# Attention's rows split on GpSimd instead of VectorE, and one group of transposes ahead of the output projection

## The chip, the cores and the metric

The kernel runs on one core of a Trainium2 chip. The metric is the device time of one execution in microseconds (us), the median of several runs. TensorE (PE; its weight loads are listed apart as PEld), VectorE (DVE), ScalarE (ACT), GpSimd (POOL) and SyncE (SP) each run their own list of instructions in order and wait for each other through semaphores.

## The reference, cut to what matters

64 sequences of 128 tokens go through one layer of width 256: an embedding with a low-rank addition, a layer norm and causal attention with 16 heads of 16, then a second norm and a feed-forward block with experts. The change is in the attention part:

```
h = W[x] + 2.0 * (A[x] @ B)                     # 64 x 128 x 256
xn = layernorm(h)
q, k, v = (xn @ Wq.T, xn @ Wk.T, xn @ Wv.T)     # 16 heads of 16
attn = softmax(mask(q @ k.T / 4), -1) @ v       # 64 x 128 x 256
h = h + attn @ Wo.T
h = h + ffn(layernorm(h))
```

## The kernel before, in words

The attention block comes first and takes about half of the time; the expert block follows and is the same in both kernels. Sequences are worked on in pairs, 32 of them. The function `body(i)` is written once for each engine and unrolled over the pairs; in it `a` = 2i is the first sequence of the pair and `b` = 2i+1 the second. The order in which the calls stand in `body` is the order of that engine's instructions. Nothing else schedules the work; semaphores (`wait_ge`, `then_inc`) tie the five lists together.

Products are made in a rounded 32-bit format in three passes (`PASSES`), so each operand of a product is needed as a high half (rounded) and a low half (the value less its high half). Which engine makes which half matters here:

- TensorE in one round: for `a` it turns the probabilities (`turn_probs`, four groups of four heads), makes scores of `b` (`scores(b, 1, 0)`), turns the next pair's normed rows (`turn_x`, line 349), projects the attention rows of the sequence before to the output (`project_out(before)`, line 433), projects keys and queries of the next pair (`project_k`, `project_q`, line 358), turns the reciprocals of the softmax's sums (`turn_recip`, line 411) and sums the values (`attend`, lines 419 and 424). Then the same for `b`, with `scores(b + 1, 0, 0)`, `turn_a` (line 332), `project_out(a)`, `project_v` (line 379), `scores(b + 1, 0, 1)` and `lora` (line 340).
- VectorE masks the scores and takes each row's maximum (`mask_scores`, line 535), copies the odd groups of turned probabilities (`copy_turned`, line 609), inverts the sums (`invert_sums`, line 543), makes the low halves (`low_x` line 616, `low_q` line 623, `low_k` line 631, `low_a` line 568), embeds and norms the next rows (`embed`, `average`, `norm`, lines 577 to 599), divides the attention rows (`norm_attention`, lines 553 and 555) and splits them (`split_attention`, lines 560 and 562: a rounded copy, then a subtraction, 128x256 each).
- ScalarE makes the exponents (`exponents`, line 725, each followed by a read of the sum), copies the even groups of turned probabilities (line 732) and makes high halves (`high_x` line 754, `high_q`, `high_k`, `high_a`).
- GpSimd, once per round: splits a piece of the expert weights (`split_piece`, lines 292 and 294, 128x288 each), takes the norm's power (`root`, line 286), and gathers the embedding rows of a later pair (`gather`: one small copy and four indirect DMAs).

Four semaphores carry the part that is changed: `attn_normed` (the divided rows `attn` are there), `attn_hi` and `attn_lo` (the halves `attn_r` are there; `project_out` waits for `attn_lo`), and `out_done` (the projection has read `attn_r`).

Of the kernel before, what the change touches and what calls it, by code (L numbers as in the profile page):

```python
# [16 lines left out]
ALU = mybir.AluOpType  # L17
ACT = mybir.ActivationFunctionType
AX_X = mybir.AxisListType.X
F32 = mybir.dt.float32  # L20
# [62 lines left out]
def need(eng, sem, count):  # L83

    if not isinstance(count, int) or count > 0:
        eng.wait_ge(sem, count)
# [85 lines left out]
def attention_block(nc, ctx, h, ffn_hi, ffn_lo, ident, ln, idx_d, emb_d, lora_a_d, lora_b_d, attn_w_d, ffn_w_d,  # L172
# [43 lines left out]
    attn = sb("attn", [P, KC * P])  # L216
# [50 lines left out]
    @block.gpsimd  # L267
    def _(pool):
        def gather(pair):

            need(pool, embedded, 2 * pair)
            nc.gpsimd.tensor_copy(idx_pair[:], idx[:, bass.ds(2 * pair, 2)]).then_inc(idx_copied, 1)  # L272
            need_before(pool, idx_in, 16, (idx_copied, pair + 1))
            for s in range(2):
                at = bass.IndirectOffsetOnAxis(ap=idx_pair[:, s:s + 1], axis=0)
                nc.gpsimd.indirect_dma_start(out=a_rows[:, s, 0:RANK], out_offset=None, in_=lora_a_d,  # L276
                                             in_offset=at).then_inc(a_in, 16)
            for s in range(2):
                at = bass.IndirectOffsetOnAxis(ap=idx_pair[:, s:s + 1], axis=0)
                nc.gpsimd.indirect_dma_start(out=emb_rows[:, s, :], out_offset=None, in_=emb_d,  # L280
                                             in_offset=at).then_inc(rows_in, 16)

        def root(pair):

            pool.wait_ge(eps_added, pair + 1)
            nc.gpsimd.tensor_tensor(rstd[:], var_eps[:], minus_half[:], ALU.pow).then_inc(rstd_ready, 1)  # L286

        def split_piece(i):

            at = bass.ds(i * PIECE, PIECE)  # L290
            pool.wait_ge(piece_in, 16 * (i + 1))
            nc.gpsimd.tensor_copy(ffn_hi[:, at], piece[:]).then_inc(piece_hi, 1)
            pool.wait_ge(piece_hi, i + 1)
            nc.gpsimd.tensor_tensor(ffn_lo[:, at], piece[:], ffn_hi[:, at].bitcast(F32),
                                    ALU.subtract).then_inc(piece_lo, 1)

        nc.gpsimd.memset(xn[:, 0, :], 0.0).then_inc(zeros_set, 1)
        nc.gpsimd.memset(a_rows, 0.0).then_inc(zeros_set, 1)
        nc.gpsimd.memset(minus_half[:], -0.5).then_inc(zeros_set, 1)
        nc.gpsimd.memset(v_wide[:], 0.0).then_inc(zeros_set, 1)  # L300
        nc.gpsimd.memset(recip[:], 0.0).then_inc(zeros_set, 1)
        pool.wait_ge(zeros_set, 5)
        pool.wait_ge(idx_in, 16)
        gather(0)
        root(0)
        gather(1)
        root(1)
        gather(2)

        def body(i, roots=True, gathers=True):  # L310
            split_piece(i)
            if roots:
                root(i + 2)
            if gathers:
                gather(i + 3)

        body(0)
        for i in range(1, PAIRS - 3):
            body(i)
        body(PAIRS - 3, gathers=False)  # L320
        body(PAIRS - 2, roots=False, gathers=False)
        body(PAIRS - 1, roots=False, gathers=False)
        nc.gpsimd.memset(ln["minus_half"][:], -0.5).then_inc(ln["half_set"], 1)
        pool.wait_ge(ln["half_set"], 1)
        ln_root(nc, pool, ln, 0)

    @block.tensor
    def _(pe):
# [15 lines left out]
        def turn_x(pair):  # L344
            pe.wait_ge(normed, 2 * pair + 2)
            need(pe, v_out, pair)
            for s in range(2):
                for k in range(KC):
                    mm = nc.tensor.transpose(misc_ps[:, (2 * k + s) * P:(2 * k + s + 1) * P],
                                             xn[:, s, k * P:(k + 1) * P], ident[:])  # L350
            mm.then_inc(x_turned, 1)
# [109 lines left out]
        def body(i, first=False, following=True, after=True):  # L461

            a, b, before = 2 * i, 2 * i + 1, 2 * i - 1
            need(pe, turn_even_out, 4 * i)
            turn_probs(a, 0)
            if following:
                pe.wait_ge(embedded, 2 * i + 4)
            else:
                pe.wait_ge(turn_odd_out, 4 * i)
            turn_probs(a, 1)  # L470
            scores(b, 1, 0)
            if following:
                turn_x(i + 1)
            if not first:
                project_out(before)
            pe.wait_ge(turn_even_out, 2 * a + 1)
            turn_probs(a, 2)
            if following:
                project_k(i + 1)
            pe.wait_ge(turn_odd_out, 2 * a + 1)  # L480
            turn_probs(a, 3)
            if first:
                pe.wait_ge(a_out, 2)
            turn_recip(a)
            scores(b, 1, 1)
            if following:
                project_q(i + 1)
            attend(a, 0)

            if following:  # L490
                pe.wait_ge(q_hi, i + 2)
                pe.wait_ge(q_lo, i + 2)
            else:
                pe.wait_ge(turn_even_out, 2 * a + 2)
            turn_probs(b, 0)
            pe.wait_ge(turn_odd_out, 2 * a + 2)
            turn_probs(b, 1)
            if following:
                qk_read(i + 1)
                scores(b + 1, 0, 0)  # L500
            if after:
                pe.wait_ge(attn_normed, a + 1)
                turn_a(i + 2)
            project_out(a)
            if following:
                project_v(i + 1)
            pe.wait_ge(turn_even_out, 2 * b + 1)
            turn_probs(b, 2)
            pe.wait_ge(turn_odd_out, 2 * b + 1)
            turn_probs(b, 3)  # L510
            if after:
                pe.wait_ge(a_out, i + 3)
            turn_recip(b)
            if following:
                scores(b + 1, 0, 1)
            if after:
                lora(i + 2)
            attend(b, 1)
# [9 lines left out]
    def _(dve):  # L528
# [21 lines left out]
        def norm_attention(n):  # L550

            dve.wait_ge(attn_done, n + 1)
            nc.vector.tensor_copy(recip_rows[:], attn_ps[:, D:2 * D]).then_inc(recip_rows_out, 1)
            dve.wait_ge(recip_rows_out, n + 1)
            nc.vector.tensor_tensor(attn[:], attn_ps[:, 0:D], recip_rows[:], ALU.mult).then_inc(attn_normed, 1)

        def split_attention(n):
            dve.wait_ge(attn_normed, n + 1)
            need(dve, out_done, n)
            nc.vector.tensor_copy(attn_r[:, 0, :], attn[:]).then_inc(attn_hi, 1)  # L560
            dve.wait_ge(attn_hi, n + 1)
            nc.vector.tensor_tensor(attn_r[:, 1, :], attn[:], attn_r[:, 0, :].bitcast(F32),
                                    ALU.subtract).then_inc(attn_lo, 1)

        def low_a(pair):
            dve.wait_ge(a_hi, pair + 1)
# [98 lines left out]
        def body(i, first=False, following=True, after=True):  # L665
            a, b, before = 2 * i, 2 * i + 1, 2 * i - 1
            if following:
                low_x(i + 1)
            copy_turned(a, 1)
            mask_scores(b, 0)  # L670
            if not first:
                add_attention(before)
            invert_sums(a)
            mask_scores(b, 1)
            copy_turned(a, 3)
            turn_recip(a)
            mask_scores(b, 2, 3)
            if following:
                low_q(i + 1)
                low_k(i + 1)  # L680
            else:
                dve.wait_ge(added, SEQS - 2)
                ln_measure(nc, ln, 0)
                ln_average(nc, dve, ln, 0)
                ln_spread(nc, dve, ln, 0)

            norm_attention(a)
            split_attention(a)
            copy_turned(b, 1)
            if following:  # L690
                mask_scores(b + 1, 0, 1)
            if after:
                low_a(i + 2)
            add_attention(a)
            invert_sums(b)
            copy_turned(b, 3)
            turn_recip(b)
            if following:
                mask_scores(b + 1, 2)
            if after:  # L700
                embed(i + 2)
                average(i + 2)
            norm_attention(b)
            if after:
                norm(i + 2)
            split_attention(b)
            if following:
                mask_scores(b + 1, 3)

# [1064 lines left out]
```

## Time and profile before

| what | value |
|---|---|
| median of 3 runs | 1383.9 us (1382.23 to 1385.48) |
| the profiled execution | 1389.43 us, its span 1387.7 us |
| PE busy over the span | 1324.7 us, 95% |
| DVE busy | 1090.6 us, 79% |
| ACT busy | 945.0 us, 68% |
| POOL busy | 599.9 us, 43% |
| mean granted TensorE clock | 0.99 of full speed |

The span runs from the first to the last instruction; the profiled time is a little longer. Matmuls overlap in the pipeline and their ends are modelled, so a PE that is shown busy may still be waiting: short waits of TensorE are better read from the starts of its weight loads (PEld). The attention block ends near 690 us; in it the rounds repeat to within some tens of nanoseconds, so one round is read closely below.

### The profile page before, as it was taken

The page shows a single profiled execution, that of the slowest core. Times are in us where ns is not written, and L with a number is a line of the kernel's source. Part 1 is how long each engine was busy: PE and PEld are TensorE (multiplying, and loading weights), DVE is VectorE, ACT ScalarE, POOL GpSimd, SP SyncE. Part 2 cuts the span into 40 slices and gives each one's busy share as a digit, 9 for nine tenths or more (in the row PEclk, how much of TensorE's full clock was granted, in tenths as well). Part 3 has the DMA queues.
Part 4 walks back from the last instruction along what each step waited for, and adds up shares of the span by engine and source line. Part 5 has one row for each costly group of instructions (what it writes and reads, how often), then busy time and mean ns, then how long its engine had stood idle before and what let it go on. Part 6 is the DMA issues. An engine that isn't in the chain of part 4 may idle for free.

```text
span 1387.7 us, 37164 instructions
## 1 busy us (share of the span) xinstructions
PE 1324.7 (95%) x10948; PEld 1132.8 (82%) x10948; DVE 1090.6 (79%) x4824; ACT 945.0 (68%) x3316; POOL 599.9 (43%) x690
## 2 busy tenths in 40 slices
PE   4999999999999999999799999999999999999996
PEld 3888888888888888888588888888878888888885
DVE  4899999999999999999588788878766555555563
ACT  3898898889888888988565556554544445544443
POOL 4232233223223323321135455545547766655555
PEclk9999999999999999999799999999999999999998
DMA  1110110011001001100012222222447666666664
GB/s 57 26 28 14 27 27 22 19 26 27 15 26 26 23 19 27 26 15 18 9 52 98 86 73 89 94 78 79 137 85 121 128 114 106 103 107 101 102 105 62
DMA packets 66865, 83.10 MB, mean 60 GB/s; under 512 B 10192, under 2 KB 59760, under 8 KB 66544
## 3 DMA queue, kind: packets, MB, share of 16 engines
q0 software_dynamic: 32384, 47.29, 18.1%
q1 hardware_dynamic: 34288, 33.43, 8.9%
q8 instruction: 97, 1.59, 0.5%
q14 instruction: 96, 0.79, 0.2%
HBM read 33.94 MB, written 46.74 MB: 58 GB/s over the span
## 4 chain that ended last, share of the span: by engine, by line
PE 37%; DMA 5%; DVE 3%; issue 3%; POOL 1%; ACT 1%; POOLq 0%; ACTq 0%; DVEq 0%; SPq 0%
PE gate_ps L1210 9%; PE gate_ps L1138 6%; PE up_ps L1138 6%; PE out_ps L1150 5%; PE out_ps L1234 5%; DMA out<-silu,xs 4%; PE up_ps L1223 1%; POOL out L1039 1%; PE misc_ps L1110 1%; PE misc_ps L1103 1%; PE aux_ps L1196 1%; PE misc_ps L1196 1%; DVE xT L1545 0%; DVE hid_lo L1414 0%; PE aux_ps L1117 0%
## 5 line engine op out<-in xcount | busy, mean ns | idle before, releaser
L725 ACT ACTIVATE probs<-probs,neg_max 128x128 f32<-128x128 f32 x1024 | 396.4, 391 | 24.0 <-DVE recip L543 17.2
L1039 POOL DMA_INDIRECT out<-silu,xs x140 | 216.7, 1548 | 140.0 <-ACT silu L1688 107.3
L535 DVE CUSTOM_DVE_ANT_0 probs<-scores_ps,mask 128x128 f32<-128x128 f32 x1024 | 228.3, 281 | 11.2 <-issue 10.3
L725 ACT ACTIVATION_READ_ACCUMULATOR probs<-probs,neg_max 128x1 f32 x1024 | 194.3, 190 | 0.0
L1210 PE MATMUL gate_ps<-ffn_hi,xT 128*128 x560 | 193.1, 405 | 0.9 <-DVE xT L1545 0.9
L286 POOL TENSOR_TENSOR rstd<-var_eps,minus_half 128x2 f32<-128x2 f32 x32 | 23.2, 725 | 386.6 <-DVE var_eps L592 386.6
L405 PE MATMUL turn_ps<-ident,probs 128*128 128x128 f32 x1024 | 148.9, 278 | 6.4 <-ACT probs L725 3.8
L1688 ACT ACTIVATE silu<-out_ps 128x256 f32<-128x256 f32 x140 | 53.9, 385 | 129.6 <-DMA out<-silu,xs 106.9
L405 PEld LDWEIGHTS turn_ps<-ident,probs 128*128 128x128 f32 x1024 | 113.3, 141 | 26.9 <-issue 26.4
L394 PE MATMUL scores_ps<-kT,qT 32*128 32x256 f32 x1536 | 124.3, 293 | 6.4 <-issue 5.4
L1210 PEld LDWEIGHTS gate_ps<-ffn_hi,xT 128*128 128x128 f32 x560 | 105.3, 188 | 22.0 <-issue 1.3
L1545 DVE TENSOR_TENSOR xT<-misc_ps,xT 128x256 fp32r<-128x256 f32 x70 | 29.7, 424 | 117.8 <-ACT xT L1673 117.8
L394 PEld LDWEIGHTS scores_ps<-kT,qT 32*128 32x128 f32 x1536 | 99.3, 183 | 27.7 <-issue 22.7
L1210 PE MATMUL gate_ps<-ffn_lo,xT 128*128 x280 | 111.2, 397 | 0.1
L732 ACT ACTIVATE probs_T<-turn_ps 128x512 f32<-128x512 f32 x128 | 75.8, 592 | 39.2 <-PE turn_ps L405 34.5
L1678 ACT ACTIVATE silu<-gate_ps 128x256 f32<-128x256 f32 x140 | 54.8, 398 | 63.9 <-PE gate_ps L1210 63.0
L609 DVE COPY probs_T<-turn_ps 128x512 f32<-128x512 f32 x128 | 87.7, 685 | 9.9 <-PE turn_ps L405 9.9
L999 POOL DMA_INDIRECT expert_rows<-later_rows,slot_int x80 | 80.9, 1011 | 23.9 <-issue 18.3
L1234 PE MATMUL out_ps<-ffn_hi,hid_hi 128*128 x280 | 80.4, 287 | 5.6 <-DVE hid_lo L1563 5.5
L1138 PE MATMUL gate_ps<-xT,ffn_hi 128*128 128x512 f32 x256 | 84.1, 410 | 1.0 <-DVE xT L1271 1.0
L535 DVE DVE_READ_ACCUMULATOR2_ANT neg_max<- 128x1 f32 x1024 | 82.2, 80 | 0.1
L276 POOL DMA_INDIRECT first_rows<-in_lora_a,idx_pair x64 | 65.7, 1026 | 36.9 <-POOL idx_pair L272 25.2
(201 smaller groups left out, 3580.7 us busy)
## 6 DMA issues: line engine op xcount, KB each, us to landing
xs<-expert_rows SPq DMA_DIRECT2D x140, 132.0 KB, 2.3
out<-h SPq DMA_DIRECT2D x16, 512.0 KB
piece<-in_ffn_w SPq DMA_DIRECT2D x32, 144.0 KB
out<-silu,xs POOLq DMA_INDIRECT x140
expert_rows<-later_rows,slot_int POOLq DMA_INDIRECT x80, 2.4
probs<-in_attn_w SPq DMA_DIRECT2D x1, 1024.0 KB, 5.1
first_rows<-in_lora_a,idx_pair POOLq DMA_INDIRECT x64
first_rows<-in_emb,idx_pair POOLq DMA_INDIRECT x64, 2.8
```

The costliest lines, as they stand in the source:

```text
L394: mm = nc.tensor.matmul(scores_ps[g][:, c * 2 * P:(c + 1) * 2 * P].rearrange("p (e k) -> p e k", e=2), qT[r:r + 32, a, c, s * P:(s + 1) * ...
L405: mm = nc.tensor.transpose(turn_ps[g % 2][:, j * P:(j + 1) * P], probs[:, 4 * g + j, :], ident[:])
L535: last = nc.vector.tensor_tensor_reduce(probs[:, 4 * g + j, :], scores_ps[g][:, j * P:(j + 1) * P], mask[:], 1.0, NEVER, ALU.add, ALU.min, ...
L609: nc.vector.tensor_copy(probs_T[:, 4 * g:4 * g + 4, :], turn_ps[1][:].rearrange("p (j q) -> p j q", j=4)).then_inc(turn_odd_out, 1)
L725: last = nc.scalar.activation(probs[:, j, :], probs[:, j, :], ACT.Exp, bias=neg_max[:, j:j + 1], scale=-1.0, accum_out=sums[:, j:j + 1])
L732: nc.scalar.activation(probs_T[:, 4 * g:4 * g + 4, :], turn_ps[0][:].rearrange("p (j q) -> p j q", j=4), ACT.Copy).then_inc(turn_even_out, 1)
L999: nc.gpsimd.indirect_dma_start(out=rows_d, out_offset=at, in_=rows[b][:, t, :], in_offset=None).then_inc(scattered[b] if k else first_in, 16)
L1039: nc.gpsimd.indirect_dma_start(out=out_d, out_offset=at, in_=silu[:, t % 2, D:2 * D], in_offset=None, compute_op=ALU.add).then_inc(result_ ...
L1138: mm = nc.tensor.matmul(ps[:], w[a][:, k, c * P:(c + 1) * P], xT[:, parity, b, k, :], start=(k == 0 and n == 0), stop=(k == KC - 1 and n = ...
L1150: mm = nc.tensor.matmul(out_ps[t // 2][:, (t % 2) * D:(t % 2 + 1) * D], hid_r[a][:, p % 2, t * P:(t + 1) * P], down_w[b][:, CH_ROUTED + p, :],
L1210: mm = nc.tensor.matmul(gate_ps[t % 2][:].rearrange("p (w n) -> p w n", w=2), xT[:, 0, a, k, at:at + P], both_w[b][:, :, k, bass.ds(column ...
L1234: mm = nc.tensor.matmul(out_ps[t % 2][:, 0:D], mid[a][:, t % 2, c * P:(c + 1) * P], whole[b][:, bass.ds(2 * column + (DOWN_AT + c * D), D) ...
```

## The change

`split_attention` moves from VectorE's list to GpSimd's. For sequence `a` it stands at the head of GpSimd's round, ahead of `split_piece`. For sequence `b` it stands after `root`, ahead of `gather`, and also waits until the next rows are normed (`rows_normed`). `norm_attention` on VectorE gets a wait for `attn_lo` of the sequence before, since `attn` is now read by another engine. On TensorE the third group of `a`'s transposes (`turn_probs(a, 2)`) comes ahead of `project_out(before)`.

```diff
+        def split_attention(n, rows_normed=0):
+            pool.wait_ge(attn_normed, n + 1)
+            need(pool, normed, rows_normed)
+            need(pool, out_done, n)
+            nc.gpsimd.tensor_copy(attn_r[:, 0, :], attn[:]).then_inc(attn_hi, 1)
+            pool.wait_ge(attn_hi, n + 1)
+            nc.gpsimd.tensor_tensor(attn_r[:, 1, :], attn[:], attn_r[:, 0, :].bitcast(F32),
+                                    ALU.subtract).then_inc(attn_lo, 1)
+
...
         def body(i, roots=True, gathers=True):
+            split_attention(2 * i)
             split_piece(i)
             if roots:
                 root(i + 2)
+            split_attention(2 * i + 1, rows_normed=2 * (i + 3) if roots else 0)
             if gathers:
                 gather(i + 3)
...
             scores(b, 1, 0)
             if following:
                 turn_x(i + 1)
+            pe.wait_ge(turn_even_out, 2 * a + 1)
+            turn_probs(a, 2)
             if not first:
                 project_out(before)
-            pe.wait_ge(turn_even_out, 2 * a + 1)
-            turn_probs(a, 2)
             if following:
                 project_k(i + 1)
...
             dve.wait_ge(recip_rows_out, n + 1)
+            need(dve, attn_lo, n)
             nc.vector.tensor_tensor(attn[:], attn_ps[:, 0:D], recip_rows[:], ALU.mult).then_inc(attn_normed, 1)
-
-        def split_attention(n):
-            dve.wait_ge(attn_normed, n + 1)
-            need(dve, out_done, n)
-            nc.vector.tensor_copy(attn_r[:, 0, :], attn[:]).then_inc(attn_hi, 1)
-            dve.wait_ge(attn_hi, n + 1)
-            nc.vector.tensor_tensor(attn_r[:, 1, :], attn[:], attn_r[:, 0, :].bitcast(F32),
-                                    ALU.subtract).then_inc(attn_lo, 1)
...
             norm_attention(a)
-            split_attention(a)
             copy_turned(b, 1)
...
             if after:
                 norm(i + 2)
-            split_attention(b)
             if following:
                 mask_scores(b + 1, 3)
```

On GpSimd, one round of before reads as follows, in program order (each row is an instruction with its output, inputs and shape, and the semaphores that it waits for).

```order
61 L292 CAST ffn_hi<-piece 128x288 [waits piece_in]
62 L294 TENSOR_TENSOR ffn_lo<-piece,ffn_hi 128x288 [waits piece_hi]
63 L286 TENSOR_TENSOR rstd<-var_eps,minus_half 128x2 [waits eps_added]
64 L272 COPY idx_pair<-idx 128x2 [waits embedded]
65 L276 DMA first_rows<-in_lora_a,idx_pair 128x16 [waits idx_copied,idx_in]
```

The same engine's round in the changed kernel:

```order
70 L292 CAST attn_r<-attn 128x256 [waits out_done,attn_normed]
71 L294 TENSOR_TENSOR attn_r<-attn,attn_r 128x256 [waits attn_hi]
72 L301 CAST ffn_hi<-piece 128x288 [waits piece_in]
73 L303 TENSOR_TENSOR ffn_lo<-piece,ffn_hi 128x288 [waits piece_hi]
74 L286 TENSOR_TENSOR rstd<-var_eps,minus_half 128x2 [waits eps_added]
75 L292 CAST attn_r<-attn 128x256 [waits out_done,normed,attn_normed]
76 L294 TENSOR_TENSOR attn_r<-attn,attn_r 128x256 [waits attn_hi]
77 L272 COPY idx_pair<-idx 128x2 [waits embedded]
78 L276 DMA first_rows<-in_lora_a,idx_pair 128x16 [waits idx_copied,idx_in]
```

Two pairs of instructions have come in, one pair ahead of the weights' split and one between the power and the gathers, where the gathers now queue behind the wait for `normed`.

On TensorE, the stretch around `project_out(before)` in before:

```order
310 L349 MATMUL misc_ps<-ident,xn 128x128 [waits v_out,normed]
311 L349 MATMUL misc_ps<-ident,xn 128x128 x3
312 L433 MATMUL attn_ps<-attn_w,attn_r 128x256 [waits attn_lo]
313 L433 MATMUL attn_ps<-attn_w,attn_r 128x256 x5
314 L405 MATMUL turn_ps<-ident,probs 128x128 [waits exps,turn_even_out]
315 L405 MATMUL turn_ps<-ident,probs 128x128 x3
316 L358 MATMUL misc_ps<-xT,attn_w 128x256 [waits x_lo,x_hi]
```

and in the changed kernel (its line numbers are 11 higher):

```order
310 L360 MATMUL misc_ps<-ident,xn 128x128 [waits v_out,normed]
311 L360 MATMUL misc_ps<-ident,xn 128x128 x3
312 L416 MATMUL turn_ps<-ident,probs 128x128 [waits exps,turn_even_out]
313 L416 MATMUL turn_ps<-ident,probs 128x128 x3
314 L444 MATMUL attn_ps<-attn_w,attn_r 128x256 [waits attn_lo]
315 L444 MATMUL attn_ps<-attn_w,attn_r 128x256 x5
316 L369 MATMUL misc_ps<-xT,attn_w 128x256 [waits x_lo,x_hi]
```

The four transposes and the six matmuls of the projection have changed places; what comes ahead of them and after them is the same. For sequence `a` the projection stays where it was, right after the two transposes of `turn_a`.

## Rows read from the trace of the kernel before

**Rows 1.** Busy time and granted clock between 100 and 660 us, rounds in steady state

```profile
core 0: us, PE busy (x) PEld busy (x) DVE busy (x) ACT busy (x) POOL busy (x), PEclk, DMA share, GB/s
100.00:660.00 560.00, 545.36 (x5925) 460.86 (x5924) 523.00 (x2647) 499.09 (x2129) 160.09 (x215) 1.00 0.09 23
```

**Rows 2.** Waits, same stretch: in total, times, longest

```profile
PEld attn_ps L433 <- DVE attn_r L562: 11.3, 54, 0.5
```

**Rows 3.** Timeline, PE: scores(b, 1, 1) of two rounds (start, length)

```profile
341.87 0.98 PE L394 MATMUL scores_ps<-kT,qT 32*128 32x256 f32 x12
...
362.09 0.98 PE L394 MATMUL scores_ps<-kT,qT 32*128 32x256 f32 x12
```

**Rows 4.** Timeline, DVE and PEld around project_out(a)

```profile
347.59 0.42 DVE L555 TENSOR_TENSOR attn<-attn_ps,recip_rows 128x256 f32<-128x256 f32 x1
348.05 0.29 DVE L560 CAST attn_r<-attn 128x256 fp32r<-128x256 f32 x1
348.38 0.42 DVE L562 TENSOR_TENSOR attn_r<-attn,attn_r 128x256 fp32r<-128x256 f32 x1
348.50 0.20 PEld L332 LDWEIGHTS attn_ps<-ident,first_rows 128*128 128x128 f32 x2
348.72 0.68 DVE L609 COPY probs_T<-turn_ps 128x512 f32<-128x512 f32 x1
348.86 0.77 PEld L433 LDWEIGHTS attn_ps<-attn_w,attn_r 128*128 128x128 f32 x6 [0.16 <-DVE attn_r L562]
```

**Rows 5.** Timeline, GpSimd's own operations and what stands beside them

```profile
355.87 0.17 DVE L592 TENSOR_SCALAR var_eps<-mean_var 128x2 f32<-128x2 f32 x1
356.11 0.73 POOL L286 TENSOR_TENSOR rstd<-var_eps,minus_half 128x2 f32<-128x2 f32 x1 [12.43 <-DVE var_eps L592]
...
362.43 0.69 DVE L609 COPY probs_T<-turn_ps 128x512 f32<-128x512 f32 x1
362.61 0.43 POOL L292 CAST ffn_hi<-piece 128x288 fp32r<-128x288 f32 x1
363.13 0.80 POOL L294 TENSOR_TENSOR ffn_lo<-piece,ffn_hi 128x288 fp32r<-128x288 f32 x1
```

**Rows 6.** Timeline from project_out(a) to the next norm

```profile
350.99 0.90 PEld L405 LDWEIGHTS turn_ps<-ident,probs 128*128 128x128 f32 x8
351.67 0.24 DVE L543 RECIPROCAL recip<-sums 128x16 f32<-128x16 f32 x1
351.99 0.14 PEld L411 LDWEIGHTS attn_ps<-ident,recip 128*128 128x128 f32 x1
352.25 0.98 PE L394 MATMUL scores_ps<-kT,qT 32*128 32x256 f32 x12
353.36 0.29 DVE L535 CUSTOM_DVE_ANT_0 probs<-scores_ps,mask 128x128 f32<-128x128 f32 x1 [0.31 <-issue]
```

**Rows 7.** Timeline from the norm to project_k: DVE, ACT, PEld

```profile
356.88 0.73 DVE L599 TENSOR_SCALAR xn<-h,mean_var,rstd 128x256 f32<-128x256 f32 x2
357.67 0.42 PEld L349 LDWEIGHTS misc_ps<-ident,xn 128*128 128x128 f32 x4 [0.17 <-DVE xn L599]
357.85 0.43 DVE L562 TENSOR_TENSOR attn_r<-attn,attn_r 128x256 fp32r<-128x256 f32 x1
358.33 0.76 PEld L433 LDWEIGHTS attn_ps<-attn_w,attn_r 128*128 128x128 f32 x6 [0.24 <-DVE attn_r L562]
358.34 0.19 ACT L725 ACTIVATION_READ_ACCUMULATOR probs<-probs,neg_max 128x1 f32 x1
358.43 0.58 ACT L754 ACTIVATE xT<-misc_ps 128x512 fp32r<-128x512 f32 x1
359.04 0.47 PEld L405 LDWEIGHTS turn_ps<-ident,probs 128*128 128x128 f32 x4
359.10 0.69 DVE L616 TENSOR_TENSOR xT<-misc_ps,xT 128x512 fp32r<-128x512 f32 x1
359.91 1.49 PEld L358 LDWEIGHTS misc_ps<-xT,attn_w 128*128 128x128 f32 x12 [0.40 <-issue]
```

## The prediction

> **What bounds the kernel now.** I first read the busy times of the attention rounds. PE is busy for 545 of 560 us, DVE for 523, ACT for 499, and the granted clock is 1.00, the higher of the two levels (2.4 GHz) [rows 1]. Three engines are nearly full, so shares don't tell which one decides; the question is which wait ends last. One round takes 362.09 - 341.87 = 20.22 us [rows 3], and there are 32 rounds.
>
> Next the waits. TensorE's loads for the output projection wait for DVE's subtraction on line 562, 54 times for 11.3 us, 0.21 us each [rows 2]. So this is a wait in each half of each round, and the changed instruction is the one waited for.
>
> Then the timeline, followed along the chain. For sequence `a`, DVE divides the rows until 347.59 + 0.42 = 348.01. Its cast and subtraction end at 348.38 + 0.42 = 348.80, and TensorE starts loading for `project_out(a)` at 348.86, having finished the loads of `turn_a` at 348.70 [rows 4]. From there TensorE has a full list: `project_v`, eight transposes, the turn of the reciprocals at 351.99, then the scores at 352.25, which end at 353.23. DVE waits 0.31 us for these scores and starts masking at 353.36 [rows 6]. From there DVE is without a gap until the norm ends at 356.88 + 0.73 = 357.61, and TensorE waits for that norm to turn the rows at 357.67 [rows 7]. ScalarE's high half follows at 358.43, DVE's low half at 359.10, `project_k` at 359.91 [rows 7]; then come queries, their halves, the attention of the next `a`, and its division. This is a closed chain through one round, and **DVE's split of `a` lies on it, DVE's split of `b` hardly does**.
>
> **The change part by part.**
>
> *What GpSimd's split costs.* GpSimd starts 0.07 us after DVE (356.04 to 356.11). A 128x288 cast takes 0.43 us there, 0.09 us later comes the subtraction, 0.80 us [rows 5]. No row shows 128x256 on GpSimd. In proportion to the columns they would take 0.38 and 0.71; as for 288 columns, 0.43 and 0.80. I take 0.40 and 0.75, between the ends, since part of each will be fixed. TensorE follows 0.06 us after, as behind DVE now (348.80 to 348.86) [rows 4]. The sum from the divided rows to the first load of the projection is 0.07 + 0.40 + 0.09 + 0.75 + 0.06 = 1.37 us (1.31 to 1.45; to 1.50 if the second and third wait ahead of the cast cost 0.05). On DVE it is 348.86 - 348.01 = 0.85 us.
>
> *Sequence a.* `project_out(a)` starts 1.37 - 0.85 = 0.52 us later (0.46 to 0.65), at 349.38. TensorE had nothing else in its list, so all of this is new idle time. What gives some of it back: the turn of the reciprocals at 351.99 waits now, as the loads ahead of it end at 350.99 + 0.90 = 351.89 and DVE's reciprocal at 351.91 [rows 6]. DVE will be ahead there by up to the 0.67 us of the split that it no longer does (348.05 to 348.72) [rows 4], so this 0.10 us goes. The scores come 0.42 us later, and the whole chain to the norm with them, because DVE waits for just these scores. DVE's freed 0.67 us becomes a longer wait in front of them.
>
> *Sequence b.* Behind the norm, everything relative to 357.61: GpSimd's halves are ready for TensorE at 357.61 + 1.37 = 358.98. TensorE ends the turn of the rows at 357.67 + 0.42 = 358.09 and now wants the third group of transposes, whose exponents end at 358.34 + 0.19 = 358.53 [rows 7]. With the same 0.12 us as from DVE's low half to `project_k` (359.79 to 359.91) they start at 358.65 and take 0.47, to 359.12. So GpSimd's split is hidden, by 0.14 us; should it take longer than 1.51 us, each excess is paid in full. The six loads of the projection take 0.71 us (358.33 to 359.04), to 359.83. `project_k` needs DVE's low half, and this needs ScalarE's high half, done at 358.43 + 0.58 = 359.01 [rows 7]. DVE, free earlier, could start at 359.05 instead of 359.10, so `project_k` starts at 359.05 + 0.69 + 0.12 = 359.86 instead of 359.91. The new order turns two short waits (0.24 and 0.40) into one long one ahead of the transposes, and gains 0.05 us (0 to 0.05).
>
> *GpSimd's other work.* The gathers move behind the split of `b`: 0.77 us from the power's end to the norm's end, and about 1.3 for the split, so they end some 2 us later than now, where the next operation starts behind them at 362.61 [rows 5]: near 364.7. Their first reader, `turn_a` of the next round, comes at 348.50 + 20.22 = 368.7 [rows 3, 4]. Hidden by 4 us; I cost it at nothing. The piece of weights is split some 7 us later, in a round that is 20 us long: nothing, also for the queue of SP, which only loads the next piece behind it. DVE's new wait in `norm_attention` is for a split that ended half a round before: nothing; were it late, the norm would queue behind it.
>
> *Sum.* Per round 0.52 - 0.10 - 0.05 = 0.37 us; by 32 rounds 11.8 us. After the last round `project_out(63)` waits for GpSimd with nothing beside it: 0.5 us. Together +12.3 us: from the profiled 1389.4 to 1401.7, and from the median of 1383.9, 5.5 us below it, to 1396.2 us. The expert block is the same. From the ends of the costs: 0.46 - 0.10 - 0.05 = 0.31 gives +10.4; 0.65 - 0.10 = 0.55 gives +18.1, so 1394 to 1402.
>
> **One rule against the rows.** The pair of operations that ran on GpSimd beside a DVE copy out of PSUM (362.43 to 363.12) took its usual time [rows 5]; beside the new split of `a` stands just such a copy, then masks. The Trainium skill (SBUF — State Buffer, the consequences listed for the ports of each engine) says that a VectorE instruction with two SBUF inputs, or one in a two-port mode, and a GpSimd instruction that reads SBUF shut each other out for its whole length, while one that takes its input from PSUM does not. By that rule the split of `a` collides with nothing. By it, the wait for `normed` ahead of the split of `b` keeps the cast away from the norm.
>
> **The rivals.**
>
> *Slower still: GpSimd is held up.* If the cast beside the copy had to wait for the copy's rest, 0.6 us more would be paid at `project_out(a)` in every round: +19 us more, near 1415; partly held up, 1403 to 1415. For it: nothing in the rows. Against it: the undisturbed pair [rows 5].
>
> *Faster: VectorE's relief decides.* DVE is busy for 93% of the rounds [rows 1] and loses 1.3 us of work in each. If GpSimd's halves came soon enough, TensorE would gain its wait of 0.16 ahead of `project_out(a)` [rows 4], the 0.10 at the reciprocals and the 0.05 at `project_k`: 0.31 by 32, -10 us, 1374. The break-even point lies at GpSimd needing 0.85 + 0.15 = 1.00 us from divided rows to projection; half-way to the full gain is 1379. The nearest rows say 1.31 at the least. It could also come out so if a stretch that I read as TensorE's is in truth DVE's.
>
> *No change: the delay is absorbed.* TensorE would need 0.37 us more of slack between 349.4 and the norm. I find the 0.10 at the reciprocals; DVE's 0.31 ahead of the masks is a wait for TensorE and no slack [rows 6]. Time 1384.
>
> **How the numbers follow.** The forecast (a longer wait ahead of `project_out(a)`, little back) gets 0.68, held up 0.09, faster 0.14, absorbed 0.09. The range for 8 in 10 takes in the bounds, 1394 to 1402, partial absorption below and a little of the held-up case above: 1385 to 1404. About 0.2% (2.8 us) is what can be told from no change: faster 0.15, same 0.10, slower 0.75.
>
> **What the changed profile would show.** GpSimd's cast of `attn_r` near 0.40 us and the subtraction near 0.75. A wait of about 0.6 us on PEld at `project_out(a)`, released by POOL. No wait there for `b`, but about 0.5 us ahead of the third group of transposes. DVE's wait ahead of the masks after `scores(b + 1, 0, 1)` longer. A round of 20.6 us. What would make me wrong: a slower clock after the longer pauses of TensorE; GpSimd's operations much shorter than those on 288 columns; or a later reader that I have taken for fixed and that moves up with DVE.

## The result, and the profile after

The changed kernel takes 1400.01 us, the median of 4 runs (1398.12 to 1400.93), against 1383.6 us (1382.23 to 1385.48): 16.4 us more, a ratio of 1.0119 with the interval 1.0106 to 1.0131. The forecast was 1396.2 us, +12.3, in a range of 1385 to 1404. In a second timing of both kernels (e2 below) the ratio was 1.0112 (1.0094 to 1.0130).

The profiled execution of after has a span of 1396.3 us. Between 100 and 660 us its row reads (compare [rows 1]):

```profile
100.00:660.00 560.00, 532.05 (x5824) 451.96 (x5823) 483.32 (x2495) 489.79 (x2090) 216.50 (x320) 1.00 0.09 23
```

DVE went from 523 to 483 us of work, POOL from 160 to 217, and PE, ACT and the number of matmuls (x5824 instead of x5925) fell a little: in the same 560 us less of the kernel is done, at the same granted clock of 1.00. Two waits of the same stretch in after (total, times, longest; compare [rows 2]), and DVE's wait on the same kind of copy in before:

```profile
PEld attn_ps L444 <- POOL attn_r L294: 17.2, 27, 0.7
...
DVE probs_T L613 <- PE turn_ps L416: 24.5, 27, 0.9
```

```profile
DVE probs_T L609 <- PE turn_ps L405: 7.2, 28, 0.6
```

The projection's wait was 54 times 0.21 us and is now 27 times 0.64: it is gone for `b`, and for `a` it grew from 0.16 [rows 4] to 0.65 us (below). A large part of the time that DVE gained it now spends in waiting for TensorE: 24.5 us instead of 7.2 on this line alone.

**The round.** Timeline of PE in after, the scores of two rounds (start, length; compare [rows 3]):

```profile
345.28 0.98 PE L405 MATMUL scores_ps<-kT,qT 32*128 32x256 f32 x12
...
365.88 0.98 PE L405 MATMUL scores_ps<-kT,qT 32*128 32x256 f32 x12
```

The round takes 20.60 us instead of 20.22. Around `project_out(a)`, in after (compare [rows 4]):

```profile
351.00 0.42 DVE L567 TENSOR_TENSOR attn<-attn_ps,recip_rows 128x256 f32<-128x256 f32 x1
351.34 0.68 DVE L613 COPY probs_T<-turn_ps 128x512 f32<-128x512 f32 x1
...
351.89 0.20 PEld L343 LDWEIGHTS attn_ps<-ident,first_rows 128*128 128x128 f32 x2
352.74 0.77 PEld L444 LDWEIGHTS attn_ps<-attn_w,attn_r 128*128 128x128 f32 x6 [0.65 <-POOL attn_r L294]
...
351.49 0.40 POOL L292 CAST attn_r<-attn 128x256 fp32r<-128x256 f32 x1 [3.67 <-DVE attn L567]
351.97 0.72 POOL L294 TENSOR_TENSOR attn_r<-attn,attn_r 128x256 fp32r<-128x256 f32 x1
```

The rows are divided at 351.42; GpSimd starts at 351.49, ends its cast at 351.89, subtracts until 352.69, and the projection's loads start at 352.74: 1.32 us after the division, where they started 0.85 us after it with DVE's split. Over 54 splits the cast took 390 to 398 ns and the subtraction 717 to 731. From there to the masks, in after (compare [rows 6]):

```profile
354.87 0.90 PEld L416 LDWEIGHTS turn_ps<-ident,probs 128*128 128x128 f32 x8
355.73 0.14 PEld L422 LDWEIGHTS attn_ps<-ident,recip 128*128 128x128 f32 x1
...
354.90 0.24 DVE L554 RECIPROCAL recip<-sums 128x16 f32<-128x16 f32 x1
...
357.15 0.29 DVE L546 CUSTOM_DVE_ANT_0 probs<-scores_ps,mask 128x128 f32<-128x128 f32 x1 [0.23 <-issue]
```

DVE's reciprocal is done at 355.14, well ahead; the turn of the reciprocals starts directly behind the transposes (the small wait of [rows 6] is gone), and the scores start at 356.04. In before the scores came 3.39 us after the projection's first load (348.86 to 352.25), now they come 3.30 us after it (352.74 to 356.04). So 0.47 us was lost at the projection (1.32 less 0.85) and 0.09 won back. The half of `b`, in after (compare [rows 7]):

```profile
360.68 0.73 DVE L603 TENSOR_SCALAR xn<-h,mean_var,rstd 128x256 f32<-128x256 f32 x2
362.90 0.69 DVE L620 TENSOR_TENSOR xT<-misc_ps,xT 128x512 fp32r<-128x512 f32 x1 [0.65 <-issue]
...
361.46 0.42 PEld L360 LDWEIGHTS misc_ps<-ident,xn 128*128 128x128 f32 x4 [0.17 <-DVE xn L603]
362.44 0.42 PEld L416 LDWEIGHTS turn_ps<-ident,probs 128*128 128x128 f32 x4 [0.56 <-issue]
362.83 0.77 PEld L444 LDWEIGHTS attn_ps<-attn_w,attn_r 128*128 128x128 f32 x6
363.70 1.49 PEld L369 LDWEIGHTS misc_ps<-xT,attn_w 128*128 128x128 f32 x12
...
362.01 0.72 POOL L294 TENSOR_TENSOR attn_r<-attn,attn_r 128x256 fp32r<-128x256 f32 x1
```

GpSimd's low half is there at 362.73, the transposes take TensorE to 362.83 without a wait behind them, and the keys' projection starts 2.24 us after the turn of the rows (361.46 to 363.70), exactly as before (357.67 to 359.91). This half costs the round nothing (e3 and e4 below).

**What the forecast had not seen: the hand-over to the expert block.** In before the attention block ends near 681 us. The last projection's first load and the first turn of the expert block's rows, in before, with GpSimd's power for that block's first norm:

```profile
678.98 1.35 PEld L433 LDWEIGHTS attn_ps<-attn_w,attn_r 128*128 128x128 f32 x6 [2.23 <-DVE attn_r L562]
...
681.38 0.72 PEld L1103 LDWEIGHTS misc_ps<-ident,first_rows 128*128 128x128 f32 x4 [1.05 <-issue]
...
669.71 1.01 POOL L158 TENSOR_TENSOR rstd<-var_eps,minus_half 128x4 f32<-128x4 f32 x1 [24.63 <-DVE var_eps L151]
```

and in after, with ScalarE's norm as well:

```profile
689.28 1.36 PEld L444 LDWEIGHTS attn_ps<-attn_w,attn_r 128*128 128x128 f32 x6 [2.54 <-POOL attn_r L294]
689.35 1.01 POOL L158 TENSOR_TENSOR rstd<-var_eps,minus_half 128x4 f32<-128x4 f32 x1
690.44 0.20 POOL L160 TENSOR_TENSOR shift<-minus_mean,rstd 128x4 f32<-128x4 f32 x1
690.68 2.07 ACT L167 ACTIVATE first_rows<-h,shift,rstd 128x256 f32<-128x256 f32 x4 [6.42 <-POOL shift L160]
693.02 0.72 PEld L1105 LDWEIGHTS misc_ps<-ident,first_rows 128*128 128x128 f32 x4 [2.38 <-ACT first_rows L167]
```

In before the power stood ready at 670.72, 8 us ahead of the last projection. In after it is queued on GpSimd behind the split of the last sequence, ScalarE's norm waits for it, and TensorE waits for the norm. From the last projection to the first turn it takes 3.74 us instead of 2.40, **1.3 us once**.

**Over the whole block.** There are 64 turns of the reciprocals, one for each sequence. From the start of the first to the start of the last is called the bracket below; it holds nearly all of the rounds. In before and in after:

```profile
L411 PEld LDWEIGHTS attn_ps<-ident,recip x64: 137/139/223, 37.9 to 673.9; 128*128 128x128 f32 x64
```

```profile
L422 PEld LDWEIGHTS attn_ps<-ident,recip x64: 137/141/148, 35.7 to 684.1; 128*128 128x128 f32 x64
```

The bracket grew from 636.0 us to 648.4. With the hand-over that is 13.7 us, and 14.0 when before is taken as 635.7, the mean with its second profile (e1).

The bracket leaves out the stretch from the last turn of the reciprocals to the last projection. Measured straight through, from the first turn of the reciprocals to the first turn of the expert block's rows, before took 643.5 and 644.1 us (e1), after 657.3 and 657.6 (e2): 13.2 to 14.1 us, the same in the mean.

### The profile page after: what moved, and what is told of

It reads as the page before. It is cut to its first block, busy times and chain, and to the rows that moved or that the text cites. A ratio compares the mean times of both kernels' runs of the same rounds, so it can differ in the third digit from the quotient of the medians.

```text
span 1396.3 us, 37227 instructions
## 1 busy us (share of the span) xinstructions
PE 1315.2 (94%) x10948; PEld 1129.4 (81%) x10948; DVE 1052.7 (75%) x4696; ACT 944.6 (68%) x3316; POOL 668.5 (48%) x818
## 4 chain that ended last, share of the span: by engine, by line
PE 40%; DVE 4%; DMA 3%; issue 1%; ACT 1%; POOL 1%; POOLq 0%; ACTq 0%; DVEq 0%
PE gate_ps L1212 11%; PE gate_ps L1140 6%; PE out_ps L1236 6%; PE up_ps L1140 5%; PE out_ps L1152 5%; DMA out<-silu,xs 3%; PE up_ps L1225 2%; PE misc_ps L1112 1%; PE misc_ps L1105 1%; PE misc_ps L1198 1%; PE aux_ps L1198 1%; POOL out L1041 1%; DVE xT L1547 0%; DVE hid_lo L1416 0%; PE aux_ps L1119 0%
## 5 line engine op out<-in xcount | busy, mean ns | idle before, releaser
L416 PE MATMUL turn_ps<-ident,probs 128*128 128x128 f32 x1024 | 149.2, 279 | 16.2 <-ACT probs L727 13.7
L292 POOL CAST attn_r<-attn 128x256 fp32r<-128x256 f32 x64 | 25.2, 394 | 167.9 <-DVE attn L567 167.9
L276 POOL DMA_INDIRECT first_rows<-in_lora_a,idx_pair x64 | 65.7, 1026 | 37.2 <-POOL idx_pair L272 24.5
```

The costliest lines, as they stand in the source:

```text
L416: mm = nc.tensor.transpose(turn_ps[g % 2][:, j * P:(j + 1) * P], probs[:, 4 * g + j, :], ident[:])
```

## The experiments

There are twelve runs, each timed against before on the same chip; e1 and e2 repeat the two kernels. The table holds for each the bracket in its own profile, its round (the value about which most rounds lie), whether its hand-over is the short one (2.40 us) or the long one (3.74), the ratio worked out from these (bracket less 635.7, plus 1.3 where the hand-over is long, over 1384), and the ratio measured.

| run | bracket | round | hand-over | ratio from the trace | ratio measured (95%) |
|---|---|---|---|---|---|
| e1 before again | 635.4 | 20.22 | short | 1.000 | 0.9990 (0.9974 to 1.0005) |
| e2 after again | 648.5 | 20.61 | long | 1.0102 | 1.0112 (1.0094 to 1.0130) |
| e3 b on GpSimd | 634.6 | 20.22 | long | 1.0001 | 1.0000 (0.9988 to 1.0011) |
| e4 a on GpSimd | 646.7 | 20.60 | short | 1.0079 | 1.0063 (1.0047 to 1.0080) |
| e5 old order | 654.5 | 20.83 | long | 1.0145 | 1.0152 (1.0135 to 1.0168) |
| e6 no norm wait | 667.2 | 21.17 | long | 1.0237 | 1.0233 (1.0215 to 1.0250) |
| e7 root early | 647.6 | 20.61 | short | 1.0086 | 1.0084 (1.0069 to 1.0100) |
| e8 b's third group first | 634.7 | 20.21 | short | 0.9993 | 0.9989 (0.9976 to 1.0002) |
| e9 order only | 635.6 | 20.22 | short | 0.9999 | 0.9998 (0.9983 to 1.0014) |
| e10 cast on VectorE | 645.7 | 20.47 | long | 1.0082 | 1.0084 (1.0069 to 1.0099) |
| e11 as e8, a on VectorE | 634.3 | 20.22 | short | 0.9990 | 0.9982 (0.9971 to 0.9994) |
| e12 as e3, root early | 634.4 | 20.22 | short | 0.9991 | 0.9994 (0.9981 to 1.0007) |

**e1, e2: the same kernels again.**

> The kernel before, unchanged, as a control. In the profiled executions the attention rounds grew by about 11 us and the rest shrank by 1 to 3 us, while the medians differ by 16.4 us. Theory 1 (the profiled execution of before had a long expert block by chance): the ratio is 1.000 within 0.1%, the round is 20.22 us again, and the time from the start of the last output projection to the end of the span comes out near 702 us, some 6 us under the 707.7 of the profiled execution. Theory 2 (the profiled expert blocks are typical): 707 us again, and the medians' extra 5 us come from somewhere else.

> The changed kernel, unchanged, as a second measurement. If the change costs only its rounds (0.38 us by 32, and 0.5 at the end), the ratio is 1.009, or 12.6 us. If it costs 16.4 us as in the first timing, 1.012, and then about 4 us lie outside the attention rounds. From the last output projection to the end 706 us as in the profile of the changed kernel if that is typical.

The ratio of before to itself is 1 within its interval. But neither theory of e1 holds as put: from the last load of the last projection to the end this profile took 706.5 us (678.5 to 1385.0), so the 707.7 of the first one was no outlier, and the other runs came out between 700.6 (e9) and 707.6 (e2). The expert block, the same in all of them, thus differs by several us between single executions. I did not trace why, and a single pair of profiles can't settle 3 us there. After stays 1.1% slower.

**e3, e4: one half each.** In e3 `a` is split on VectorE again, in e4 `b` (and TensorE's order is that of before).

```diff
 def body(i, roots=True, gathers=True):          # GpSimd, e3
-    split_attention(2 * i)
     split_piece(i)
...
 norm_attention(a)                               # VectorE, e3
+split_attention(a)
```

> Half of the change: sequence b is split on GpSimd behind the norm, with the third group of transposes ahead of its output projection; sequence a is split on VectorE as before. My theory (only the split of a is on the chain): the first load of the projection of a comes 0.85 us after the divided rows as before, the round is 20.17 to 20.22 us, time 1382 to 1384, ratio 0.999 to 1.000. Rival (both halves cost): a round of 20.4 us, +6 us, 1.004. Rival (VectorE's relief shortens the chain): 20.0 us, -7 us, 0.995.

> The other half: sequence a is split on GpSimd, sequence b on VectorE as before, TensorE's order as before. My theory: the whole loss is here. Round 20.22 + 0.47 - 0.10 + 0.05 (b has VectorE's split again ahead of the masks) = 20.64 us, +13.5 us, ratio 1.010. Rival (the loss is shared by both halves): 20.4 us, 1.004.

e3 has rounds of 20.22 us and a ratio of 1.0000; e4 has rounds of 20.60. The whole loss of the round is the split of `a`, and VectorE's relief by the split of `b` is worth nothing in the round. Both rivals, a shared loss and a gain from the relief, fall. In time e4 came out lower than I expected, 1.0063 instead of 1.010. Against e2 it is 6.8 us faster, and bracket (1.8) and hand-over (1.3) name only 3.1 of them; the rest I did not find in the traces.

**e5, e9: the order of TensorE.** e5 puts the projection of `b` back in front with both splits on GpSimd; e9 makes only the new order, with both splits on VectorE.

```diff
+if not first:                                   # e5
+    project_out(before)
 pe.wait_ge(turn_even_out, 2 * a + 1)
 turn_probs(a, 2)
-if not first:
-    project_out(before)
```

> Both splits on GpSimd, but TensorE keeps the order of before (the output projection of b ahead of the third group of transposes). My theory: the order is what hides b's split. The projection then waits until 1.32 us behind the norm (the price measured at a), and its 0.71 and the transposes' 0.45 follow, so the keys' projection starts 2.5 us behind the norm instead of 2.3: a round of 20.8 us instead of 20.60, about +22 us over before, ratio 1.016. Rival (the order makes no difference, since the keys' projection waits for the low half of the rows anyway): 20.60 us, 1.012.

> Only TensorE's order is changed, both splits stay on VectorE. My theory: the projection of b starts later but fits ahead of the keys' projection, which waits for the rows' low half in either order: a round of 20.22 us, ratio 1.000. Rival (the new order costs by itself): over 20.3 us, 1.003 and more.

Timeline of e5, TensorE's loads behind the turn of the rows:

```profile
344.00 0.43 PEld L360 LDWEIGHTS misc_ps<-ident,xn 128*128 128x128 f32 x4 [0.16 <-DVE xn L603]
345.33 0.77 PEld L444 LDWEIGHTS attn_ps<-attn_w,attn_r 128*128 128x128 f32 x6 [0.90 <-POOL attn_r L294]
...
346.47 1.49 PEld L369 LDWEIGHTS misc_ps<-xT,attn_w 128*128 128x128 f32 x12
```

The projection waits 0.90 us, the keys' projection starts 2.47 us behind the turn of the rows instead of 2.24, and the round is 20.83. So the new order hides the split of `b`, and with that split on GpSimd it is worth 0.22 us of a round; the rival, that the order makes no difference there, falls. In e9 the order is worth nothing and costs nothing: a round of 20.22, a ratio of 0.9998. It hides a wait and is no gain by itself.

**e6: the split of b beside the norm.**

```diff
-split_attention(2 * i + 1, rows_normed=2 * (i + 3) if roots else 0)
+split_attention(2 * i + 1)
```

> The changed kernel without the wait for the next rows' norm ahead of b's split: GpSimd's cast then starts together with VectorE's norm of the rows. If the two do not disturb each other: a round of 20.60 us, ratio 1.012, the norm's two instructions 0.73 us together as before. Rival by the rule on the shared pair of SBUF ports (SBUF — State Buffer): one holds up the other; the norm ends up to 0.4 us later, and as the norm is on the chain, the round is 21.0 us, +25 us, 1.018.

Timeline of e6, DVE's norm, GpSimd's split and TensorE's load behind the norm:

```profile
351.73 1.36 DVE L603 TENSOR_SCALAR xn<-h,mean_var,rstd 128x256 f32<-128x256 f32 x2
...
351.74 0.39 POOL L292 CAST attn_r<-attn 128x256 fp32r<-128x256 f32 x1
352.21 0.72 POOL L294 TENSOR_TENSOR attn_r<-attn,attn_r 128x256 fp32r<-128x256 f32 x1
...
353.14 0.42 PEld L360 LDWEIGHTS misc_ps<-ident,xn 128*128 128x128 f32 x4 [0.79 <-DVE xn L603]
```

The norm's two instructions take 1.36 us instead of 0.73, GpSimd's take what they always take, and TensorE's wait for the norm grows from 0.17 to 0.79. The round is 21.17, 0.57 more than with the wait, and the ratio 1.0233. The rival was right in kind and too small in size: it allowed 0.4 us, about the length of the cast, and the norm lost 0.63. The Trainium skill (SBUF — State Buffer, the consequences listed for the ports of each engine) says that whichever of the two issues first has the shared pair of ports for its whole instruction and the other is blocked fully. The trace agrees in that one side loses and the other is undisturbed. The size agrees only in part: the norm lost 0.63 us beside 1.11 us of GpSimd's work. Which of the two was first can't be told, as their records start 0.01 us apart.

The kernel before has the same collision once, in a round without gathers, where GpSimd goes straight from the power to the piece of weights. Timeline of before:

```profile
640.26 0.41 POOL L292 CAST ffn_hi<-piece 128x288 fp32r<-128x288 f32 x1
640.32 1.39 DVE L599 TENSOR_SCALAR xn<-h,mean_var,rstd 128x256 f32<-128x256 f32 x2
640.76 0.79 POOL L294 TENSOR_TENSOR ffn_lo<-piece,ffn_hi 128x288 fp32r<-128x288 f32 x1
...
641.75 0.43 PEld L349 LDWEIGHTS misc_ps<-ident,xn 128*128 128x128 f32 x4 [0.81 <-DVE xn L599]
```

Its round took 20.8 us; two others in before took 20.5 and 20.6, and all three recur in e1 and e9 at the same places. They are gone in e3 and e12, whose brackets are 1 us shorter than before's. After has two longer rounds of its own, 20.7 and 21.0 us, which recur in e2; in neither is the norm stretched (none of its 64 instructions is). What made these two and the first two of before longer I did not trace.

**e7, e12: the hand-over.** GpSimd's power for the next block goes back ahead of the last split; e12 does this on e3.

```diff
 split_piece(i)
+if i == PAIRS - 1:
+    nc.gpsimd.memset(ln["minus_half"][:], -0.5).then_inc(ln["half_set"], 1)
+    pool.wait_ge(ln["half_set"], 1)
+    ln_root(nc, pool, ln, 0)
```

> The changed kernel, with the power of the second layer norm's first group back ahead of the last split of b on GpSimd (behind the last piece of the weights). In the changed kernel it starts at 689.35 us, behind the split of the last sequence, where it was done by 671 us before, and the first matmul of the expert block starts 6.1 us behind the last output projection instead of 4.7. My theory: that queue is the cause; 4.7 us again, rounds of 20.60 us, 1.4 us less than the changed kernel, ratio 1.010 to 1.011. Rival (the hand-over is longer because the last split itself is late): 6.1 us stays.

> As e3 (only b on GpSimd), with the power of the next block's norm ahead of the last split as in e7. Rounds of 20.22 us as in e3 and a hand-over of 4.7 us instead of 6.1: 1.4 us less than e3, about 2.5 us less than before, since three longer rounds of before are gone as well: ratio 0.998. If the hand-over stays at 6.1: 0.999 to 1.000.

Timeline of e7, TensorE's loads at the hand-over:

```profile
690.71 1.35 PEld L445 LDWEIGHTS attn_ps<-attn_w,attn_r 128*128 128x128 f32 x6 [2.72 <-POOL attn_r L294]
693.11 0.71 PEld L1106 LDWEIGHTS misc_ps<-ident,first_rows 128*128 128x128 f32 x4 [1.05 <-issue]
```

The hand-over is 2.40 us again, with the last split still on GpSimd: the queue was the cause of the longer one, and the rival (the late split itself) falls. (The 4.7 and 6.1 us of the expectations run from the last load of the projection to the first load of the expert weights; here that is 691.7 to 696.47, 4.8 us.) The same holds in e12. In all fourteen profiles the hand-over is one of these two values, 3.74 where the power is queued behind the last split and 2.40 where it is not.

What this brings over the whole block is less sure. TensorE's loads for the last sum over the values (`attend`), in after and then in e7:

```profile
685.93 0.81 PEld L435 LDWEIGHTS attn_ps<-probs_T,v_wide 128*32 128x32 f32 x32
```

```profile
686.50 1.48 PEld L436 LDWEIGHTS attn_ps<-probs_T,v_wide 128*32 128x32 f32 x32 [0.22 <-issue]
```

TensorE's granted clock here was 1.00 (2.4 GHz) in after, from 685.2 to 687.1 us, and 0.50 (1.2 GHz) in e7, from 685.3 to 688.5. In the last two rounds TensorE waits more, and its clock goes between the two levels at places that differ from one execution to the next: in after it was back at 1.00 for this `attend` and at 0.50 again from 688, in e7 it stayed at 0.50. The stretch from the last turn of the reciprocals to the last projection took 5.2 us in after and 6.7 in e7. The two profiles of before show the same: 5.1 us with the clock at 1.00 from 670 to 676 us, and 6.3 in e1 with the clock at 0.50 from 670 on. Straight through, from the first turn of the reciprocals to the first turn of the expert block's rows, e7 took 656.8 us against 657.3 and 657.6 for after: 0.5 to 0.9 us less, not 1.3. The measured ratio fell by 0.0028 against e2, more than either, but the two intervals allow for that. e12 measured 0.9994 where I expected 0.998, and its interval overlaps with that of e3, so the timings don't show this gain there. The table's ratio from the trace leaves the same stretch out, up to 1.7 us or 0.0012 in a run.

**e10: a smaller dose.** For `a`, VectorE makes the rounded copy and GpSimd only subtracts.

```diff
 norm_attention(a)                               # VectorE
+cast_attention(a)
...
-    split_attention(2 * i)                      # GpSimd
+    split_attention(2 * i, rows_normed=None)    # for a: the subtraction alone
```

> A smaller dose: for a VectorE makes the rounded copy (0.04 + 0.29 us) and GpSimd only the subtraction (0.07 + 0.72 + 0.06); b as in the changed kernel. From divided rows to projection 1.18 us instead of 1.32. My theory (what a's split takes is paid in full, one for one): a round of 20.46 us, +8 + 1.4 us over before, 1.007. Rival (the loss comes from GpSimd having been put there at all, by its being disturbed or disturbing): 20.6 us stays, 1.011.

Timeline of e10:

```profile
351.55 0.42 DVE L568 TENSOR_TENSOR attn<-attn_ps,recip_rows 128x256 f32<-128x256 f32 x1
...
352.39 0.72 POOL L295 TENSOR_TENSOR attn_r<-attn,attn_r 128x256 fp32r<-128x256 f32 x1 [4.02 <-DVE attn_r L573]
...
353.16 0.77 PEld L445 LDWEIGHTS attn_ps<-attn_w,attn_r 128*128 128x128 f32 x6 [0.52 <-POOL attn_r L295]
```

From division to load it takes 1.19 us, and most rounds take 20.46 to 20.50. With 0.85 us (round 20.22) and 1.32 us (round 20.60) these are three points: from 1.19 to 1.32 the round grows by 0.13, one for one; from 0.85 to 1.19 by 0.25 of 0.34, short by the 0.09 at the reciprocals. It is the length of the split that counts, not that GpSimd was used.

**e8, e11: a cover for a as well.** TensorE turns the third group of `b` ahead of `project_out(a)`, as the change does in the other half. e8 keeps both splits on GpSimd, e11 has `a` on VectorE. Both have e7's hand-over.

```diff
+pe.wait_ge(turn_even_out, 2 * b + 1)
+turn_probs(b, 2)
 project_out(a)
 if following:
     project_v(i + 1)
-pe.wait_ge(turn_even_out, 2 * b + 1)
-turn_probs(b, 2)
```

> As e7, and TensorE turns the third group of b's probabilities ahead of the output projection of a, as the change does for the other half. My theory (TensorE's idle 0.65 us behind turn_a is what the split of a costs): the transposes start when ScalarE's exponents are there, 0.3 us behind turn_a's loads, and fill 0.44 us of the wait; the round falls from 20.60 to about 20.32 us, +4 us over before, ratio 1.003. Rival (the round is bound elsewhere, for example by ScalarE or VectorE): 20.6 us, 1.011.

> As e8, but a is split on VectorE as before (b on GpSimd). My theory: with b's transposes in front, TensorE reaches the projection of a when the exponents allow it, 0.9 us behind turn_a's loads, when GpSimd's split is done too; so the engine of a's split no longer matters and the round is 20.21 us as in e8, ratio 0.999. Rival (e8 owes its time to VectorE's relief): a round of 20.3 us or more, 1.004.

Timeline of e8 around `project_out(a)`:

```profile
346.20 0.20 PEld L344 LDWEIGHTS attn_ps<-ident,first_rows 128*128 128x128 f32 x2
346.71 0.42 PEld L417 LDWEIGHTS turn_ps<-ident,probs 128*128 128x128 f32 x4 [0.31 <-issue]
347.10 0.77 PEld L445 LDWEIGHTS attn_ps<-attn_w,attn_r 128*128 128x128 f32 x6
...
346.28 0.72 POOL L294 TENSOR_TENSOR attn_r<-attn,attn_r 128x256 fp32r<-128x256 f32 x1
```

GpSimd is done at 347.00, and the transposes lead to 347.10: no wait for it is left. The projection starts 0.90 us after the loads of `turn_a` (346.20 to 347.10), no earlier than in after (0.85), but the 0.42 us of the four transposes no longer stand behind it. The round is 20.21, the whole 0.39 us gone, 0.11 more than I expected: I had counted 0.28. In e11 the round is 20.22 with VectorE in GpSimd's place, so with the cover the engine of the split no longer matters, and the rival that gives the credit to VectorE's relief falls. e11 is the one kernel here whose interval lies wholly below 1: 0.9982 (0.9971 to 0.9994), about 2.5 us, of which its bracket shows 1.4; one such interval among twelve is thin evidence of a gain.

## Why the prediction was right, point by point

- **The bound.** A closed chain with DVE's split of `a` on it and that of `b` beside it: shown by e3 and e4, and by dose in e10. The steps of the chain kept their sizes: the masks start 1.11 us after the scores (352.25 to 353.36, now 356.04 to 357.15), and TensorE waits 0.17 for the norm in both. One link was not named: the norm starts 0.04 us after GpSimd's power ends (356.84 to 356.88) [rows 5, 7], so the power is on the chain too.
- **Where DVE's wait went.** It was said to grow ahead of the masks. There it fell from 0.31 to 0.23 us; the longer wait is two instructions earlier, at the copy of the turned probabilities (24.5 us in all instead of 7.2).
- **The price on GpSimd.** Predicted 1.37 us (0.40 and 0.75); measured 1.32 (0.40 and 0.72). The subtraction goes nearly with the columns (0.80 us on 288 of them would give 0.71). The added delay was 0.47, not 0.52.
- **Given back at the reciprocals.** Predicted 0.10, measured 0.09.
- **The half of b.** Hidden, by 0.14 us as predicted. Measured, GpSimd ends 0.10 us before the projection's loads, and with the 0.05 us of its hand-over to TensorE only 0.05 is left. The 0.05 us that DVE's earlier readiness should have brought at the keys' projection did not come: this term was 0. DVE starts its low half 0.09 us behind ScalarE's high half in both kernels (359.01 to 359.10 before, 362.81 to 362.90 after, where it had been idle for 0.65 us), so its own masks did not hold it.
- **Per round** 0.37 predicted, 0.38 measured. That these agree so closely is luck: an error of 0.05 in the price and one of 0.05 in the gain cancel.
- **The end of the block: the step that missed.** I checked the gathers and the weights' split for what is queued behind the new waits, but not `ln_root` behind the last body. The hand-over grew by 1.3 us, and e7 shows that this queue is the cause. The 0.5 us that I put at the last projection is there: from the division to the projection's loads it takes 1.32 us (687.96 to 689.28) instead of 0.85 (678.13 to 678.98). It comes ahead of the hand-over, not in place of it.
- **The sum.** +12.3 us was predicted. The traces show 13.2 to 14.1; the timings show 16.4 (14.7 to 18.1) and, by the ratio of 1.0112, 13 to 18. Between 1 and 3 us of the first timing are in no part of the traces that I could name. The spread of the expert block in single profiles (700.6 to 707.7 us) is larger than that, so their cause stays open.
- **The rivals.** Faster by VectorE's relief: refuted by two pairs. e3 differs from e9 only in the engine that splits `b` and in the wait of `norm_attention` that goes with it, and both have rounds of 20.22 us; e8 differs from e11 only in the engine that splits `a`, behind a cover, and the rounds are 20.21 and 20.22. Absorbed: 0.09 of 0.47 was. Held up: not at `a`, whose operations run at their usual length beside the copy; but real beside the norm, where the change's own wait prevents it (e6).

## What to carry to other kernels

Work taken off an engine that was busy for 93% gained nothing here, because the operation moved is the one that the next engine waits for. Price such a move from the release ahead of it to the start of its reader, on both engines, and not by busy time. If the moved operation must take longer, look for an instruction of the waiting engine that is ready in time and put it in front; such a cover hid the split in both halves here, and made the choice of engine irrelevant. And follow every queue that the moved work joins through to what stands behind the last iteration.

## What the runs showed of the hardware

A per-row scale and shift on VectorE (128x256, all in SBUF) is stretched from 0.73 to 1.36 us for two instructions when a cast and a subtraction run on GpSimd at the same time, and GpSimd is not slowed (in e6 its cast took 391 to 398 ns over 52, in after 390 to 398). A copy out of PSUM beside the same pair of operations is not stretched (0.68 us). I had taken this for a possibility against GpSimd, and it fell on VectorE.

The same 32 loads of the last `attend` took 0.81 us at a granted clock of 1.00 (after) and 1.48 us at 0.50 (e7). In the last rounds of the block the clock changed between these levels, at different places in two executions of the same kernel. What decides the place I did not trace.
